# A three-layer attention/FFN block on eight cores: weights of the first projection in k, q and v parts, dequantisation step 0 ahead of k's transposes, residuals added inside open PSUM groups

## Chip, cores and metric

The kernel runs on the 8 cores of one Trainium2 chip. Each core takes one half of one of four sequences of 512 tokens and needs nothing from another core. The time is the device time of the slowest core in microseconds (us); lower is better.

## What is computed

```python
x = x + attn_a(layernorm(x))   # linear attention with decay per head, blocks of 64, 16 heads of 16
x = x + ffn(layernorm(x))      # 256 -> 1024 -> 256, weights 4-bit with scales per 64, plus rank 16
x = x + attn_b(layernorm(x))   # rotary, random sine/cosine features, heads mixed per token
x = x + ffn(layernorm(x))      # the same weights again
# attn_a: q, k, v = split(x @ Wqkv + bqkv); per block: scores = (q k^T) * decay; o = scores v + (q * q_decay) S
#         S = block_decay * S + (k * k_decay)^T v; return o @ Wout + bout
# ffn: w_up = ((w_up_q - 7.5) * scale).T + lora_a @ lora_b, likewise w_down; relu between
```

x is (4, 512, 256) in float32.

## The kernel before, in words

A core's tokens lie in four tiles (slots) of 128 rows: two of its own and two of the other half, which attention A needs as keys. The five engines each run one hand-written list of instructions; semaphores alone order the work between them. Nearly every matmul operand is split in a rounded high part (fp32r, cast by ACT) and a low part (the rest, subtracted on POOL or DVE), and each product is three matmuls.

**Start (0 to about 25 us).** SP issues the loads one after another: x, then Wqkv in two halves by rows (`qkv_in0`, 384 KB, all of q, k and v for the first 128 features; `qkv_in1` for the other 128), with the small `vec` between, then tables, the low-rank and scale weights `lora`, the quantised `up_q`, masks, `row`, and more. DVE normalises x, PE transposes it into T[0] and T[1], and ACT copies each to `xT_hi` (L510, two halves); between the two, ACT casts the second half of Wqkv (L513). PE then projects k, then q, transposes k (L1172), does `part(0)` of the dequantisation (L1127: the scale matmul; L1128: the low-rank product) and projects v in two pairs of slots. On DVE, in order: `sel_r` (L738), the two low parts of `lora` (L744, 1024 and 512 columns; the line is of form out = (a * column) + b with both tensors in SBUF), `part(0)` (L751, L759), four `k_dec` (L771), four `v_pad` (L779), `part(1)`. On POOL: the low parts of Wqkv (L393, six of 256 columns, the last held back until DVE has finished `lora`), the causal mask times decay (L408, waits for ACT's exponentials L525 and for a table), then q times the head masks (L416, two instructions). Scores cannot begin before `part(1)` is whole, and PE's `part(2)` (the L1127 that follows) waits for the same.

**The mixing stage of attention B (about 79 to 90 us).** The down projection of the other half's tile ends in T[0] (`ffn_down("0o")`). DVE and POOL form products per token for two token tiles t (L293), and PE sums and turns them with matmuls against a permuted identity (L1388): SUMS[t][g] for two groups g, eight k each. ACT (L656) and DVE (L1008) then spread each sum into eight head places with a mask, one head per ACT instruction, the two taking turns on a bank; PE gathers the spread tiles (L1405) and the output projection (L1094, L1098) follows. The residual of x enters as `xres` by one matmul with the identity for each tile (L1395), for which DVE first adds the bias to T[0] (L1014). `keep_busy` is matmul work without use of the result.

Of the kernel before, what the change touches and what calls it, by code (L numbers as in the profile page):

```python
# [24 lines left out]
P = 128  # L25
# [130 lines left out]
def hybrid_block(nc, x, wqkv, wout, wb, wo, up_q, dn_q, lora, cols, rows, table, table2, out):  # L156
    with ExitStack() as ctx:
# [15 lines left out]
        qkv_f, qkv_hi, qkv_lo = sb("qkv_f", [P, KT, 3 * D]), sb("qkv_hi", [P, KT, 3 * D], F32R), sb("qkv_lo", [P, KT, 3 * D], F32R)  # L173
        wb_f, wb_hi, wb_lo = (t[:, :, 0:WB] for t in (qkv_f, qkv_hi, qkv_lo))
# [61 lines left out]
        for n in ("ident_in table_in masks_in x_in0 x_in1 x_in2 qkv_in0 qkv_in1 vec_in row_in lora_in up_in dn_in out_in wb_in wo_in table2_in moved_in0 moved_in1 "  # L236
# [3 lines left out]
                  "scores_ready probs_ready pv_done o_ready o_hi o_lo attn_out xb0 xb1 xb2 xb3 x1_ready x2_ready x2_oth "  # L240
# [39 lines left out]
        SPREAD_ACT, POOL_HEADS = 3, 6  # L280
        WARM_START, WARM_PHASES, WARM_LAST = 2, 3, 13
# [74 lines left out]
        def _(sp):  # L356
            sp.dma_start(xin[:, 0:2, :], x[:, 0:2, :]).then_inc(s["x_in0"], 16)
            sp.dma_start(xin[:, 2:4, :], x[:, 2:4, :]).then_inc(s["x_in1"], 16)
            sp.dma_start(qkv_f[:, 0, :], wqkv[:, 0, :]).then_inc(s["qkv_in0"], 16)
            sp.dma_start(vec[:], cols).then_inc(s["vec_in"], 16)  # L360
            sp.dma_start(qkv_f[:, 1, :], wqkv[:, 1, :]).then_inc(s["qkv_in1"], 16)
# [9 lines left out]
            sp.wait_ge(s["qkv_lo"], 6)  # L371
# [15 lines left out]
        def _(pool):  # L387
# [3 lines left out]
            def qkv_low(kt, c0, c1):  # L391
                pool.wait_ge(s["qkv_hi"], kt + 1)
                pool.tensor_tensor(qkv_lo[:, kt, c0:c1], qkv_f[:, kt, c0:c1], low(qkv_hi[:, kt, c0:c1]), ALU.subtract).then_inc(s["qkv_lo"], 1)  # L393
# [94 lines left out]
        def _(act):  # L488
# [17 lines left out]
            act.wait_ge(s["qkv_in0"], 16)  # L506
            act.activation(qkv_hi[:, 0, :], qkv_f[:, 0, :], ACT.Copy).then_inc(s["qkv_hi"], 1)
# [143 lines left out]

            act.wait_ge(s["mix_ready"], 4)
            for t, heads in ((0, range(HG)), (1, range(SPREAD_ACT))):
                act.wait_ge(s["otr_ready"], 2 * t + 2)
                for hh in heads:
                    act.activation(spread_out(1, t, hh, hh + 1).squeeze(2), SUMS[t][1][:, 0:P].rearrange("p (c m) -> p c m", c=HD), ACT.Copy,  # L656
# [12 lines left out]
        def _(dve):  # L669
# [70 lines left out]

            dve.wait_ge(s["lora_hi"], 1)
            dve.wait_ge(s["table_in"], 16)
            for first, (c0, c1) in enumerate(((0, HID), (HID, L_ALL))):
                dve.scalar_tensor_tensor(out=lora_r[:, c0:c1], in0=low(lora_r[:, c0:c1]), scalar=cst[:, C_LOW + first:C_LOW + first + 1], in1=lora_f[:, c0:c1],  # L744
                                         op0=ALU.mult, op1=ALU.add).then_inc(s["lora_lo"], 1)
# [747 lines left out]
```

## Time and profile before

| | us |
|---|---|
| median of 3 timed runs | 113.88 (113.6 to 113.93) |
| the profiled execution's own time | 113.2 |
| span of its slowest core, core 1 | 111.1 |
| spans of all cores | 109.7 to 111.1 |
| PE busy, of the span | 101.8 (92%) |
| DVE / ACT / POOL busy | 74.6 / 51.2 / 42.3 |

The span runs from a core's first to its last instruction; 2.1 us lie around it. TensorE's granted clock is 0.996 to 1.000 on all cores.

### The profile page before, as it was taken

What the parts mean: (1) busy time and instruction counts of PE and PEld (TensorE: products, weight loads), DVE (VectorE), ACT (ScalarE), POOL (GpSimd) and SP (SyncE); (2) the same over time, 40 slices, a digit from 0 to 9 for tenths busy, and PEclk for the clock granted to TensorE, in tenths of its full rate; (3) what the DMA queues carried; (4) which work ended last, traced back from release to release, by engine and by line L of the source; (5) the groups of instructions that cost most, each with busy time, mean ns of one, the idle gap of its engine ahead of it and who ended that gap; (6) DMA issues with size and microseconds to landing.
All of it is one profiled execution on the core that took longest, in us unless ns stands there. A gap on an engine that the chain in (4) does not pass through costs nothing.

```text
span 111.1 us, 2167 instructions; the slowest of 8 cores (109.7 to 111.1 us)
## 1 busy us (share of the span) xinstructions
PE 101.8 (92%) x844; PEld 85.3 (77%) x844; DVE 74.6 (67%) x179; ACT 51.2 (46%) x120; POOL 42.3 (38%) x40
## 2 busy tenths in 40 slices
PE   0976899959999999899999999999999999999990
PEld 0435789946426766499999999999999879799990
DVE  0395673979999798994555754949999837724211
ACT  4045999999503403545331343516977321242100
POOL 7002848979607996444980420000381000000000
DMA  2999999980000200000000110000000000000011
GB/s 27 277 251 298 321 247 247 356 303 22 3 0 3 66 28 6 0 0 6 0 0 0 24 23 6 0 0 0 0 9 0 0 0 6 0 0 0 0 53 47
DMA packets 3034, 7.30 MB, mean 66 GB/s; under 512 B 464, under 2 KB 1360, under 8 KB 2768
## 3 DMA queue, kind: packets, MB, share of 16 engines
q1 hardware_dynamic: 2880, 7.09, 22.0%
q8 instruction: 7, 0.11, 0.4%
q10 hardware_dynamic: 144, 0.07, 0.3%
q14 instruction: 3, 0.02, 0.1%
HBM read 6.76 MB, written 0.26 MB: 63 GB/s over the span
## 4 chain that ended last, share of the span: by engine, by line
PE 75%; DVE 10%; DMA 7%; issue 2%; ACT 2%; SPq 1%; DVEq 0%
PE bank L1040 9%; PE bank L1039 9%; PE bank L1038 9%; PE bank L1206 8%; DMA qkv_f<-wqkv 7%; PE bank L1388 6%; PE bank L1053 4%; PE bank L1078 3%; PE bank L1221 3%; PE bank L1164 3%; PE bank L1354 2%; PE bank L1073 2%; PE bank L1074 2%; PE bank L1277 2%; PE bank L1230 2%
## 5 line engine op out<-in xcount | busy, mean ns | idle before, releaser
L1206 PE MATMUL bank<-q_heads,kT 128*128 128x512 f32 x24 | 12.1, 605 | 0.0
L597 ACT ACTIVATE h_hi<-bank 128x512 fp32r<-128x512 f32 x10 | 6.0, 600 | 12.6 <-PE bank L1040 10.8
L1038 PE MATMUL bank<-dn_hi,h_hi 128*128 128x256 f32 x40 | 11.4, 286 | 0.0
L1039 PE MATMUL bank<-dn_hi,h_lows 128*128 128x256 f32 x40 | 11.3, 282 | 0.0
L344 DVE SCALAR_TENSOR_TENSOR h_lows<-bank,h_hi 128x512 fp32r<-128x512 f32 x10 | 6.8, 688 | 6.6 <-ACT h_hi L597 6.6
L1040 PE MATMUL bank<-dn_lo,h_hi 128*128 128x256 f32 x40 | 11.2, 281 | 0.0
L1038 PE MATMUL bank<-xT_hi,up_hi 128*128 128x256 f32 (+1 forms) x36 | 10.1, 279 | 0.0
L1039 PE MATMUL bank<-xT_hi,up_lo 128*128 128x256 f32 (+1 forms) x36 | 10.0, 279 | 0.0
L1040 PE MATMUL bank<-xT_lo,up_hi 128*128 128x256 f32 (+1 forms) x36 | 10.0, 278 | 0.0
L393 POOL TENSOR_TENSOR qkv_lo<-qkv_f,qkv_hi 128x256 fp32r<-128x256 f32 x6 | 5.1, 878 | 10.0 <-DVE xn L695 6.8
L277 DVE TENSOR_TENSOR attending<-bank,decay 128x512 f32<-128x512 f32 x12 | 8.0, 683 | 0.2
L492 ACT ACTIVATE rs_t<-mv,eps 128x2 f32<-128x2 f32 (+1 forms) x6 | 1.8, 296 | 13.6 <-DVE mv L686 9.1
L1040 PEld LDWEIGHTS bank<-dn_lo,h_hi 128*128 128x128 f32 x40 | 7.6, 189 | 0.0
L293 POOL TENSOR_TENSOR decay<-up_f,after 128x512 f32<-128x512 f32 x2 | 2.1, 1055 | 14.3 <-DVE up_f L972 14.3
L1039 PEld LDWEIGHTS bank<-dn_hi,h_lows 128*128 128x128 f32 x40 | 7.5, 188 | 0.0
L1038 PEld LDWEIGHTS bank<-dn_hi,h_hi 128*128 128x128 f32 x40 | 7.5, 188 | 0.0
L445 POOL TENSOR_TENSOR dn_lo<-dn_f,dn_hi 128x512 fp32r<-128x512 f32 x4 | 5.1, 1285 | 5.6 <-ACT dn_hi L557 3.5
L1053 PE MATMUL bank<-v_pad 128*128 128x512 f32 (+1 forms) x6 | 4.6, 946 | 2.6 <-POOL v_pad L389 2.6
L1038 PEld LDWEIGHTS bank<-xT_hi,up_hi 128*128 128x128 f32 x36 | 6.8, 190 | 0.1
L1039 PEld LDWEIGHTS bank<-xT_hi,up_lo 128*128 128x128 f32 x36 | 6.8, 189 | 0.1
L1040 PEld LDWEIGHTS bank<-xT_lo,up_hi 128*128 128x128 f32 x36 | 6.8, 190 | 0.0
L699 DVE TENSOR_TENSOR xT_lo<-bank,xT_hi 128x512 fp32r<-128x512 f32 (+1 forms) x6 | 3.9, 646 | 4.3 <-ACT xT_hi L510 2.0
(200 smaller groups left out, 290.5 us busy)
## 6 DMA issues: line engine op xcount, KB each, us to landing
up_f<-up_q SPq DMA_DIRECT2D x1, 1024.0 KB, 12.6
dn_f<-dn_q SPq DMA_DIRECT2D x1, 1024.0 KB, 16.0
qkv_f<-wqkv SPq DMA_DIRECT2D x2, 384.0 KB, 6.9
attending<-lora SPq DMA_DIRECT2D x1, 768.0 KB, 9.6
row<-rows SPq DMA_DIRECT2D x1, 576.0 KB, 14.2
xin<-x SPq DMA_DIRECT2D x2, 256.0 KB, 4.0
qkv_f<-wb SPq DMA_DIRECT2D x1, 512.0 KB, 7.6
cst<-table SPq DMA_DIRECT2D x1, 320.0 KB, 7.7
```

What stands on the lines that cost most here:

```text
L277: return dve.tensor_tensor(probs[:, i % 4, :].rearrange("p (h q) -> p h q", h=nh), S[i % 2][:, :].rearrange("p (h q) -> p h q", h=nh), dec ...
L344: dve.scalar_tensor_tensor(out=dst, in0=ps, scalar=0.0, in1=low(h_hi[:, ms, cols_]), op0=ALU.max, op1=ALU.subtract).then_inc(s[f"h_lo{k}"], 1)
L393: pool.tensor_tensor(qkv_lo[:, kt, c0:c1], qkv_f[:, kt, c0:c1], low(qkv_hi[:, kt, c0:c1]), ALU.subtract).then_inc(s["qkv_lo"], 1)
L445: pool.tensor_tensor(PARTS_LO[4 + i], PARTS[4 + i], low(PARTS_HI[4 + i]), ALU.subtract).then_inc(s["dn_lo"], 1)
L597: act.activation(h_hi[:, ms, cols_], ps, ACT.Relu).then_inc(s[f"h_hi{k}"], 1)
L699: dve.tensor_tensor(xT_lo[:, :, dst], ps, low(xT_hi[:, :, dst]), ALU.subtract).then_inc(s[f"lo{k}"], 1)
L1038: pe.matmul(ps, a_hi, b_hi, start=start, stop=False)
L1039: pe.matmul(ps, a_lo, b_hi, start=False, stop=False)
L1040: return pe.matmul(ps, a_hi, b_lo, start=False, stop=stop)
L1053: pe.matmul(ps[:, 0:operand.shape[1]], operand[:, 0:P], operand, start=True, stop=True)
L1206: pe.matmul(S[i % 2][:, :], slot_keys(kT[:, g, :], sl), q_heads[:, g, h0:h0 + nh, QSLICE[sl]], start=True, stop=True).then_inc(s["scores_r ...
L1388: ins = pe.matmul(SUMS[t][g][:, 0:P], prod[t][:, c0:c0 + P], by_place, start=k == 0, stop=step == len(steps) - 1 and k == ks[-1])
```

## The change

Wqkv is laid out in three parts, k, q, v, each [128, 2, 256] and 256 KB, and loaded by three transfers (k, q, `vec`, v). ACT casts k, copies the first half of xT, casts q, copies the second half, casts v. POOL makes three low parts of 512 columns, and no longer waits for `lora` before the last. ACT's cast of `lora` and DVE's low part of it are split: 1280 columns at the old place, and the last 256 later, on ACT behind kT, on DVE between the last `v_pad` and `part(1)`. On PE, v's first pair and `part(0)` come ahead of k's transposes, v's second pair behind them.

In the mixing stage T[0] stays an open accumulation group: PE adds xbias to it by one matmul with the identity, and opens T[1] with a matmul whose result ACT then overwrites with `xres`. These two stand in place of the three `keep_busy` matmuls; the two L1395 matmuls and DVE's L1014 go. The sums of t = 1 are ordered by group: g = 0 up to k = 5, then k = 0, 1 of g = 1, then k = 6, 7 of g = 0, then the rest of g = 1. Four of the eight heads of (g 0, t 1) move from DVE to ACT, and DVE takes its four after them.

```diff
-            sp.dma_start(qkv_f[:, 0, :], wqkv[:, 0, :]).then_inc(s["qkv_in0"], 16)
+            sp.dma_start(qkv_f[:, PART_K], wqkv[:, PART_K]).then_inc(s["k_in"], 16)
+            sp.dma_start(qkv_f[:, PART_Q], wqkv[:, PART_Q]).then_inc(s["q_in"], 16)
             sp.dma_start(vec[:], cols).then_inc(s["vec_in"], 16)
-            sp.dma_start(qkv_f[:, 1, :], wqkv[:, 1, :]).then_inc(s["qkv_in1"], 16)
+            sp.dma_start(qkv_f[:, PART_V], wqkv[:, PART_V]).then_inc(s["v_in"], 16)
...
             pool.wait_ge(s["xn0"], SLOTS)
-            qkv_low(0, D, 2 * D)
-            qkv_low(1, D, 2 * D)
-            qkv_low(0, 0, D)
-            qkv_low(1, 0, D)
-            qkv_low(0, 2 * D, 3 * D)
+            qkv_low(PART_K)
+            qkv_low(PART_Q)
+            qkv_low(PART_V)
             pool.wait_ge(s["lora_lo"], 2)
-            qkv_low(1, 2 * D, 3 * D)
...
+            act.wait_ge(s["k_in"], 16)
+            act.activation(qkv_hi[:, PART_K], qkv_f[:, PART_K], ACT.Copy).then_inc(s["qkv_hi"], 1)
             for half in range(2):
                 act.wait_ge(s["tr0"], half + 1)
                 act.activation(xT_hi[:, :, half * 2 * P:(half + 1) * 2 * P], features(T[half]), ACT.Copy).then_inc(s["hi0"], 1)
-                if half == 0:
-                    act.wait_ge(s["qkv_in1"], 16)
-                    act.activation(qkv_hi[:, 1, :], qkv_f[:, 1, :], ACT.Copy).then_inc(s["qkv_hi"], 1)
+                act.wait_ge(s["v_in" if half else "q_in"], 16)
+                act.activation(qkv_hi[:, PART_Q + half], qkv_f[:, PART_Q + half], ACT.Copy).then_inc(s["qkv_hi"], 1)
...
-            act.activation(lora_r, lora_f, ACT.Copy).then_inc(s["lora_hi"], 1)
+            act.activation(lora_r[:, 0:HID + D], lora_f[:, 0:HID + D], ACT.Copy).then_inc(s["lora_hi"], 1)
             for m in range(KT):
...
+            act.activation(lora_r[:, HID + D:L_ALL], lora_f[:, HID + D:L_ALL], ACT.Copy).then_inc(s["lora_hi"], 1)
             decays(3, HG).then_inc(s["exps"], 1)
...
+            lora_low(0, 0, HID)
+            lora_low(1, HID, HID + D)
...
+            dve.wait_ge(s["lora_hi"], 2)
+            lora_low(1, HID + D, L_ALL)
             part(1)
...
+            act.activation(T[1][:, 0:D], xres[:, 1, :], ACT.Copy).then_inc(s["x2_own"], 1)
             act.wait_ge(s["mix_ready"], 4)
-            for t, heads in ((0, range(HG)), (1, range(SPREAD_ACT))):
+            for g, t, heads in ((1, 0, range(HG)), (0, 1, range(SPREAD_DVE, HG)), (1, 1, range(SPREAD_ACT))):
...
-            for g, t, h0, c0, c1 in ((0, 0, 0, 0, HD), (0, 1, 0, 0, HG), (0, 1, 0, HG, HD), (1, 1, SPREAD_ACT, 0, HD)):
+            for g, t, h0, h1 in ((0, 0, 0, HG), (0, 1, 0, SPREAD_DVE), (1, 1, SPREAD_ACT, HG)):
+                dve.wait_ge(s["otr_ready"], 2 if t == 0 else 3 + g)
+                if t:
+                    dve.wait_ge(s["spread_act"], 2 * HG - SPREAD_DVE + SPREAD_ACT if g else 2 * HG - SPREAD_DVE)
...
-            keep_busy(S[0], WARM_PHASES)
+            pe.wait_ge(s["xb1"], 3)
+            pe.matmul(T[0][:, 0:D], ident, xbias[:, 2, :], start=False, stop=False)
...
+            keep_busy(T[1], 1, cst[:, 0:D], stop=False).then_inc(s["res_free"], 1)
...
+            pe.wait_ge(s["prod_dve"], 3)
+            sums(1, 0, (0, 1))
+            pe.wait_ge(s["prod_pool"], 3)
+            sums(1, 0, (2, 3))
+            pe.wait_ge(s["prod_dve"], 4)
+            sums(1, 0, (4, 5))
+            sums(1, 1, (0, 1))
+            pe.wait_ge(s["prod_dve"], 5)
+            sums(1, 0, (6, 7)).then_inc(s["otr_ready"], 1)
+            sums(1, 1, range(2, HKV)).then_inc(s["otr_ready"], 1)
-            for t in range(2):
-                pe.matmul(T[t][:, 0:D], ident, xres[:, t, :], start=True, stop=False)
```

## Rows read from the trace of the kernel before

**Rows 1.** The first line of the page, and the spans by core.
```profile
span 111.1 us, 2167 instructions; the slowest of 8 cores (109.7 to 111.1 us)
core 1: 111.1 us, clock 1.000
```

**Rows 2.** Timeline of core 1, start: start us, length us, engine, line, operation.
```profile
9.07 0.76 PE L1047 MATMUL bank<-cst,xn 128*128 128x128 f32 x4 [0.24 <-DVE xn L695]
10.61 0.84 ACT L513 ACTIVATE qkv_hi<-qkv_f 128x768 fp32r<-128x768 f32 x1 [1.37 <-DMA qkv_f<-wqkv]
11.35 0.58 ACT L510 ACTIVATE xT_hi<-bank 128x512 fp32r<-128x512 f32 x1
17.02 1.02 PEld L1172 LDWEIGHTS bank<-cst,kT 128*128 128x128 f32 x8
18.36 0.19 PEld L1038 LDWEIGHTS bank<-qkv_hi,xT_hi 128*128 128x128 f32 x1
...
21.34 0.19 PEld L1127 LDWEIGHTS bank<-h_lows,sel_r 128*128 128x128 f32 x1
```

**Rows 3.** Timeline of core 1, from dequantisation part 0 to part 2.
```profile
18.63 0.69 DVE L751 SCALAR_TENSOR_TENSOR up_f<-up_f,bank 128x512 f32<-128x512 int32 x1 [1.69 <-PE bank L1127]
22.68 0.68 DVE L751 SCALAR_TENSOR_TENSOR up_f<-up_f,bank 128x512 f32<-128x512 int32 x1
24.30 0.47 PE L1127 MATMUL bank<-h_lows,sel_r 128*128 128x512 f32 x1 [1.25 <-DVE up_f L759]
```

**Rows 4.** Line L744 on core 0: durations in ns, shortest, median, longest.
```profile
L744 DVE SCALAR_TENSOR_TENSOR h_lows<-h_lows,cst,attending x2: 745/1016/1286, 14.3 to 15.5; 128x1024 fp32r<-128x1024 f32 x1, 128x512 fp32r<-128x512 f32 x1
```

**Rows 5.** Timelines of cores 0, 1 and 5, a pair of rows each.
```profile
10.56 3.68 POOL L393 TENSOR_TENSOR qkv_lo<-qkv_f,qkv_hi 128x256 fp32r<-128x256 f32 x4 [0.42 <-ACT qkv_hi L513]
14.33 1.95 DVE L744 SCALAR_TENSOR_TENSOR h_lows<-h_lows,cst,attending 128x1024 fp32r<-128x1024 f32 x2 [1.39 <-ACT h_lows L530]
...
11.53 3.68 POOL L393 TENSOR_TENSOR qkv_lo<-qkv_f,qkv_hi 128x256 fp32r<-128x256 f32 x4 [1.37 <-ACT qkv_hi L513]
14.72 2.23 DVE L744 SCALAR_TENSOR_TENSOR h_lows<-h_lows,cst,attending 128x1024 fp32r<-128x1024 f32 x2 [0.81 <-ACT h_lows L530]
...
11.29 3.68 POOL L393 TENSOR_TENSOR qkv_lo<-qkv_f,qkv_hi 128x256 fp32r<-128x256 f32 x4 [1.70 <-ACT qkv_hi L513]
14.59 2.12 DVE L744 SCALAR_TENSOR_TENSOR h_lows<-h_lows,cst,attending 128x1024 fp32r<-128x1024 f32 x2 [0.92 <-ACT h_lows L530]
```

**Rows 6.** Timeline of core 1: ACT's exponentials and POOL behind them.
```profile
15.72 1.57 ACT L525 ACTIVATE decay<-cst,nslope 128x128 f32<-128x128 f32 x5
17.72 2.40 POOL L408 TENSOR_TENSOR decay<-decay,cst 128x1024 f32<-128x1024 f32 x1
20.07 2.75 POOL L416 TENSOR_TENSOR q_heads<-qT,cst 128x1536 f32<-128x1536 f32 x1
```

**Rows 7.** Timeline of core 3: ACT's exponentials and DVE's part 1.
```profile
16.36 1.57 ACT L525 ACTIVATE decay<-cst,nslope 128x128 f32<-128x128 f32 x5
22.08 0.68 DVE L751 SCALAR_TENSOR_TENSOR up_f<-up_f,bank 128x512 f32<-128x512 int32 x1
```

**Rows 8.** Timeline of core 1, mixing stage.
```profile
82.03 1.42 PEld L1388 LDWEIGHTS bank<-cst,decay 128*128 128x128 f32 x12 [0.15 <-DVE decay L293]
83.36 3.65 PEld L1388 LDWEIGHTS bank<-cst,attending 128*128 128x128 f32 x32
83.90 1.28 DVE L293 TENSOR_TENSOR attending<-up_f,bank 128x512 f32<-128x512 f32 x2
86.93 0.73 PEld L1395 LDWEIGHTS bank<-after,cst 128*128 128x128 f32 x4
87.24 0.88 ACT L656 ACTIVATE v_pad<-bank,cst 128x128 f32<-128x128 f32 x3 [1.24 <-PE bank L1388]
88.23 0.82 DVE L1008 TENSOR_TENSOR v_pad<-bank,cst 128x640 f32<-128x640 f32 x1
```

**Rows 9.** The chain that ended last on core 1: start us, us, what.
```profile
87.20 0.87 PE bank L1395 x4
```

More of the change, by code:

```diff
@@ L739, in _, with lora_low @@
                               ALU.mult, ALU.add).then_inc(s["sel_r"], 1)
+            def lora_low(second, c0, c1):
+                dve.scalar_tensor_tensor(out=lora_r[:, c0:c1], in0=low(lora_r[:, c0:c1]), scalar=cst[:, C_LOW + second:C_LOW + second + 1], in1=lora_f[:, c0:c1],
+                                         op0=ALU.mult, op1=ALU.add).then_inc(s["lora_lo"], 1)
             dve.wait_ge(s["lora_hi"], 1)
             dve.wait_ge(s["table_in"], 16)
-            for first, (c0, c1) in enumerate(((0, HID), (HID, L_ALL))):
-                dve.scalar_tensor_tensor(out=lora_r[:, c0:c1], in0=low(lora_r[:, c0:c1]), scalar=cst[:, C_LOW + first:C_LOW + first + 1], in1=lora_f[:, c0:c1],
-                                         op0=ALU.mult, op1=ALU.add).then_inc(s["lora_lo"], 1)
+            lora_low(0, 0, HID)
+            lora_low(1, HID, HID + D)
             def part_scaled(i):
@@ L1048, in transposes, with keep_busy @@
                 ins.then_inc(s[f"tr{k}"], 1)
-            def keep_busy(ps, n, operand=ident):
+            def keep_busy(ps, n, operand=ident, stop=True):
                 for _ in range(n):
-                    pe.matmul(ps[:, 0:operand.shape[1]], operand[:, 0:P], operand, start=True, stop=True)
+                    ins = pe.matmul(ps[:, 0:operand.shape[1]], operand[:, 0:P], operand, start=True, stop=stop)
+                return ins
             def others_transposes():
@@ L1161, in _ @@
                     if w is qkv_lo:
[L1162 removed]
+                        pe.wait_ge(s["qkv_lo"], 2)
                     for kt in range(KT):
[L1164 removed]
+                        ins = pe.matmul(O[m][:, :], w[:, PART_Q, kt, m * P:(m + 1) * P], t[:, kt, :], start=kt == 0 and t is xT_hi and w is qkv_hi,
                                         stop=w is qkv_lo and kt == KT - 1)
                 ins.then_inc(s["q_proj"], 1)
[L1167 to L1175 removed]
+            pe.wait_ge(s["qkv_hi"], 3)
+            pe.wait_ge(s["qkv_lo"], 3)
             for pair in range(2):
                 for j in range(2):
[L1178 removed]
+                    ins = tok(T[pair][:, j * D:(j + 1) * D], xT_hi, xT_lo, tile(2 * pair + j), qkv_hi[:, PART_V], qkv_lo[:, PART_V], 0, D)
                 ins.then_inc(s["v_proj"], 1)
+                if pair == 0:
+                    part(0)
+                    pe.wait_ge(s["kT_ready"], 2)
+                    for sl in range(SLOTS):
+                        for g in range(KT):
+                            ins = pe.transpose(M[sl // 2][:, sl % 2 * D + g * P:sl % 2 * D + (g + 1) * P], slot_keys(kT[:, g, :], sl), ident)
+                        if sl % 2:
+                            ins.then_inc(s["k_tr"], 1)
             part(1)
@@ L1317, in ffn_down @@
                         h_low = h_lo_oth[:, m, :] if k == "0o" else h_lo_own[:, m, tile(t)]
-                        ins = three(o[:, 0:D], (h_hi[:, m, tile(t)], h_low), (dn_hi[:, m, :], dn_lo[:, m, :]), m == 0, m == HT - 1)
+                        ins = three(o[:, 0:D], (h_hi[:, m, tile(t)], h_low), (dn_hi[:, m, :], dn_lo[:, m, :]), m == 0, m == HT - 1 and k != "0o")
                     ins.then_inc(s[f"down_done{k}"], 1)
@@ L1392, in _ @@
-            pe.wait_ge(s["xb2"], 1)
-            pe.wait_ge(s["x2_oth"], 1)
-            for t in range(2):
-                pe.matmul(T[t][:, 0:D], ident, xres[:, t, :], start=True, stop=False)
-            for g in range(KT):
-                if g:
-                    pe.wait_ge(s["spread_act"], HG + SPREAD_ACT)
+            pe.wait_ge(s["xb1"], 3)
+            pe.matmul(T[0][:, 0:D], ident, xbias[:, 2, :], start=False, stop=False)
+            pe.wait_ge(s["norm_sq"], 1)
+            pe.wait_ge(s["masks_in"], 16)
@@ new lines, in _, with sums @@
+            keep_busy(T[1], 1, cst[:, 0:D], stop=False).then_inc(s["res_free"], 1)
+            by_place = cst[:, C_BY_PLACE:C_BY_PLACE + P]
+            def sums(t, g, ks):
+                for k in ks:
+                    c0 = k * D + g * P
+                    ins = pe.matmul(SUMS[t][g][:, 0:P], prod[t][:, c0:c0 + P], by_place, start=k == 0, stop=k == 7 - (t == 0))
+                return ins
+            for sem, n, ks in (("prod_dve", 1, (0, 1)), ("prod_pool", 1, (2, 3)), ("prod_dve", 2, (4, 5))):
+                pe.wait_ge(s[sem], n)
+                for g in range(KT):
+                    sums(0, g, ks)
@@ L1400, in _ @@
+            for g in range(KT):
+                pe.wait_ge(s["spread_act"], 2 * HG - SPREAD_DVE + (SPREAD_ACT if g else 0))
+                pe.wait_ge(s["spread_dve"], 2 + g)
                 for kt in range(KT):
-                    pe.wait_ge(s["spread_dve"], 4 if g else 2 + kt)
                     for par in range(2):
```

90 lines of the change are left out of this document (33 added, 57 removed).

## The prediction

> **What bounds the kernel now.** I read the page first: PE is busy for most of a span of 111.1 us, and the slowest core is core 1 [rows 1]. Then the chain that ended last. It runs over PE almost throughout from 24 us on, but before that it goes through a wait that no engine can shorten: ACT sat idle 1.37 us until the second half of Wqkv had landed at 10.61, and only behind that cast came the second half of xT at 11.35 [rows 2]. From there it goes through k's and q's projections, k's transposes, dequantisation step 0, and then DVE alone up to part 1, whose end lets PE start part 2 at 24.30 after 1.25 us of idle time [rows 3]. Third, the timelines of the other cores, to see whether this stage sets how the cores differ: on core 3 the same DVE instruction starts at 22.08 instead of 22.68 [rows 3, 7]. Behind part 2 I take the work as rigid: PE, fed by DVE, sets the pace, and ACT and POOL have gaps of microseconds. So the start is worth what it moves part 2, and the mixing stage what it moves its own last gather.
>
> **Start, the removed wait.** q's part needs 512 KB of weights landed instead of 768, so I expect it well before 10.61, when the last of the 768 had landed: a third of them less, at the pace of the start some 1 to 2 us. ACT then casts q behind the first half of xT and copies the second half as soon as PE's transposes of tiles 2 and 3 are done, 9.07 + 0.76 = 9.83, with a release about 9.87 [rows 2]. It started at 11.35: 1.48 us earlier. k's low part is then one POOL instruction of 512 columns, released by the last normalised tile (as the transposes at 9.07 are, so about 9.4); two of 256 took 3.68 / 2 = 1.84 when queued [rows 5], so it ends by 11.3 at the latest. PE needs it after the four products on the second half of xT, near 11.0: 0 to 0.3 us late, and I take 0.
>
> **Start, the reordering.** The 24 matmuls of v took 21.34 - 18.36 = 2.98, a pair of slots 1.49; the eight transposes took 18.36 - 17.02 less the two matmuls of part 0, 1.00 [rows 2]. Putting 1.49 in front of part 0 instead of 1.00 costs 0.49. DVE reaches part 0 at 18.63 - 1.48 + 0.49 = 17.64 and, with the same work behind it (22.68 - 18.63 = 4.05), the end of the last v_pad at 21.69 instead of 22.68 [rows 3]: 0.99 earlier.
>
> **Start, the added low part.** The new instruction has the form of L744. Of 1024 columns it took 1.286 us, of 512 0.745 [rows 4], so 0.54 per 512 columns: 256 columns are 0.745 - 0.27 = 0.475, some 0.40 from start to start. With 0.40 alone the gain would be 0.99 - 0.40 = 0.59.
>
> But it has two tensors in SBUF, and POOL is at work. Core 0 shows the pair of L744 alone, 1.95 us, since POOL had ended at 10.56 + 3.68 = 14.24, before 14.33. On core 1 POOL ended at 15.21, 0.49 into the pair, and the pair took 2.23, 0.28 longer. On core 5 POOL ended at 14.97, 0.38 into it, and the pair took 2.12, 0.17 longer [rows 5]. Both fit one reading: DVE stands still until 0.21 before the end of POOL's recorded instruction. DVE's part instructions, with one operand in PSUM, show nothing of the kind: 0.69 and 0.68 us at 18.63 and 22.68 [rows 3], both under POOL's mask work [rows 6]. In the old order both L744 were over before the masks began, and POOL's last L393 was even held behind them.
>
> The Trainium skill says the same of the cause (SBUF — State Buffer, Who interferes with whom): a DVE instruction with two SBUF inputs against a GpSimd instruction that reads SBUF is blocked whole, by whichever was issued first. By that rule the sum is the one below; without it, it would be a gain.
>
> What POOL does at 21.69: the causal mask lasts 20.07 - 17.72 = 2.35 to the next start, then q times head masks 2.75 [rows 6]. The causal mask waits for ACT's exponentials, done at 15.72 + 1.57 = 17.29, which depend on lora's arrival and don't move (the split of the cast adds perhaps 0.1). With the last L393 gone from in front, the mask starts at 17.29, the head masks run 19.64 to 22.39. Core 1: DVE is let through at 22.39 - 0.21 = 22.18, part 1 starts at 22.58, against 22.68 before. Of 0.99 us gained, 0.89 is given back.
>
> Core 3, where lora came later: exponentials done at 16.36 + 1.57 = 17.93 [rows 7], head masks end at 17.93 + 2.35 + 2.75 = 23.03, part 1 at 23.03 - 0.21 + 0.40 = 23.22 against 22.08, 1.14 later. Part 2 follows part 1 by 24.30 - 22.68 = 1.62 [rows 3]: 24.84 on core 3, against the slowest before, 24.30. So the slowest core changes, and the stage loses 0.54. DVE's own arrival doesn't matter as long as it falls within that POOL instruction.
>
> SP issues one more transfer, so later loads are issued about 0.45 us later, but the queue is behind from 5 us on and the bytes are the same: between 0 and 0.45, taken as 0. The `wb` transfer goes out earlier, behind everything: nothing.
>
> **Mixing stage.** Sums: 32 weight loads of t = 1 start 83.36, the next ones 86.93, 0.1116 each [rows 8]. In front, three keep_busy matmuls (six passes, 0.67) give way to two of 256 columns; L1395's four passes took 0.87 [rows 9], so 0.20 more, of which the idle 0.15 in front of 82.03 takes most: 0.05 late, t = 1 starts at 83.41. In the new order PE asks for DVE's product with k = 4, 5 after 8 passes, at 84.30, instead of after 16. DVE's two products take 1.28 from 83.90, the first done at 84.58 [rows 8], plus 0.05 release: a new wait of 0.33. Then 24 passes, 2.68: the sums end at 87.31 instead of 86.93, 0.38 late. Removing L1395 (0.87) and L1014 pays only where PE is the last to arrive at the gather of g = 1. It isn't: the path is last sum, three ACT heads (87.24, 0.88), then DVE's five heads (88.23, 0.82) [rows 8], all unchanged and 0.38 late. The four heads moved to ACT start near 86.3, end near 87.4, and ACT waits for the last sum until 87.6, so they are hidden by 0.2; above 1.3 us they would push the end. PE's gather of g = 0 then ends about 0.2 before g = 1 can start. Cost of the stage: +0.38; bounds 0 (the product in time) to 0.6 (heads late too).
>
> **Sum.** +0.54 + 0.38 = +0.92 on core 3 as the slowest; if its lateness is not there, -0.10 + 0.38 = +0.28 on core 1. One core of eight tends to be late, so I take +0.9. Against the profiled execution: 113.2 becomes 114.1, a span of 112.0. The median shown is 0.7 above that execution, and moves alike: 113.88 + 0.9 = 114.8.
>
> **Rivals.** Times are 113.88 plus the sum. (1) DVE isn't blocked, or slips through: lora's low part costs 0.40 and the stage gains 0.59; with the sums' new wait it comes to -0.21, 113.7. For it: on the page nothing shows an instruction of 256 columns beside a POOL instruction of 2.75. Against it: two cores with one and the same offset. It decides at a block of 0.19 us for core 1: with less the stage covers the 0.38. Chance 0.18. (2) Not slower: not blocked, and the sums end in time since the product is ready or PE arrives later: -0.59, 113.3. Against it, 0.28 us between asking and ready is more than the release. Chance 0.10. (3) The block is there but lora comes evenly on all cores or the sums lose nothing: between -0.1 and +0.4, 114.0. Chance 0.12. (4) q's part lands as late as the second half did, 10.61: ACT, which takes things in order, then holds the second half of xT until about 11.1, and 0.24 is gained instead of 1.48. Then 0.24 - 0.49 - 0.40 loses 0.65 on core 1 even unblocked, +1.03 with the sums: 114.9. For it, the arrival on core 1. It hurts from 9.4 on. Chance 0.05.
>
> **Numbers.** The forecast has 0.55. Its own range is 114.3 to 115.3: 0.2 below for a lora that isn't as late, 0.5 above for later loads. To hold 8 in 10 the range reaches down over (3) and (1): 113.5 to 115.3. No change means within 0.3% (0.34 us), about what a measurement of this kernel can tell. Faster: (2) with 0.10 and half of (1), 0.09: 0.19. The same: the rest of (1), 0.09, and 0.08 of (3): 0.17. Slower: forecast, (4) and 0.04 of (3): 0.64.
>
> **What would show it.** In the profile after: ACT's second xT copy at about 9.9 on core 1 and no ACT wait for q; DVE's 256-column low part lasting about 1 us (core 1) to 1.8 us instead of 0.475, ending with POOL's first L416 instruction; PE idle about 0.3 us within the sums of t = 1, waiting for DVE; the last gather about 0.4 later measured from the end of the down projection; and a core with late lora as the slowest. I am wrong if the low part lasts 0.5 us, or if POOL isn't within the head masks when DVE comes to it.

## The result

The changed kernel is slower: 117.33 us median of five runs (116.5 to 117.58) against 113.93 (113.6 to 117.79) for the kernel before, run beside it. The ratio is 1.026, 95% interval 1.0205 to 1.0321. The forecast was 114.8 with a range up to 115.3, so the direction was right and the size was not: some 3.4 us were lost where 0.9 were expected. The ratios in this document leave out, on both sides, executions well above the fastest of their kernel, most of them with one core at half clock for some 10 us in mid-kernel.

The line numbers below are those of the kernel each fence belongs to. In the changed kernel L744 is the low part of `lora`, L756 and L764 are DVE's two steps of a dequantisation part, L1132 and L1133 are PE's two matmuls of one, L1194 the state products, L1213 the scores, L415 POOL's head masks and L1392 the sums of the mixing stage.

The page of the changed kernel, its first line and the granted TensorE clock in 40 equal slices (tenths, 9 is full). The page is that of the slowest core, core 7:

```profile
span 115.6 us, 2158 instructions; the slowest of 8 cores (111.5 to 115.6 us)
...
PEclk9997699996799999999999999999999999999999
```

The spans and mean granted clocks by core, in the same execution:

```profile
core 0: 111.9 us, clock 0.999
core 1: 114.3 us, clock 0.985
core 2: 113.4 us, clock 0.985
core 3: 111.5 us, clock 1.000
core 4: 113.9 us, clock 0.985
core 5: 115.2 us, clock 0.970
core 6: 115.1 us, clock 0.970
core 7: 115.6 us, clock 0.970
```

Before, core 1 stood at 111.1 with a clock of 1.000 [rows 1], and no core was below 0.996. Now only the two cores with a clock of 0.999 and more are anywhere near that. The clock column is the finding. A mean of 0.985 looks like nothing, but a mean hides where the loss sits. Core 1 in slices of 1 us (length, PE's busy time with its instructions, granted clock, DMA's share, GB/s):

```profile
26.00:27.00 1.00, 1.00 (x9) 0.86 0.07 26
27.00:28.00 1.00, 1.00 (x4) 0.50 0.00 0
28.00:29.00 1.00, 1.00 (x3) 0.50 0.00 0
29.00:30.00 1.00, 1.00 (x3) 0.50 0.00 0
30.00:31.00 1.00, 1.00 (x4) 0.94 0.03 8
```

For (0.14 + 0.50 + 0.50 + 0.50 + 0.06) / 0.50 = 3.4 us PE ran at 0.50 of its clock, 1.2 GHz instead of 2.4, and it was busy all that time. I call this a fall. Cores 2 and 4 have one like it; core 5 has one twice as long (24.2 to 31.0); cores 6 and 7 have two, at 10 to 13 and at 27 to 31; cores 0 and 3 have none. On core 5 the clock was down before part 2 began, while PE still stood idle (its slice of 24 to 25 us, then its first matmul behind the wait):

```profile
24.00:25.00 1.00, 0.00 (x0) 0.60 0.93 291
```

```profile
25.26 0.76 PE L1132 MATMUL bank<-h_lows,sel_r 128*128 128x512 f32 x1 [2.78 <-DVE up_f L764]
```

What went ahead of the fall on core 1 is in its timeline (start us, length us, engine, line, operation, idle time ahead and its releaser):

```profile
20.89 2.74 POOL L415 TENSOR_TENSOR q_heads<-qT,cst 128x1536 f32<-128x1536 f32 x1
21.93 1.97 DVE L744 SCALAR_TENSOR_TENSOR h_lows<-h_lows,cst,attending 128x256 fp32r<-128x256 f32 x1
25.45 0.48 PE L1132 MATMUL bank<-h_lows,sel_r 128*128 128x512 f32 x1 [3.14 <-DVE up_f L764]
...
27.03 3.42 PE L1213 MATMUL bank<-q_heads,kT 128*128 128x512 f32 x4
...
30.75 1.88 PE L1213 MATMUL bank<-q_heads,kT 128*128 128x512 f32 x4
```

The low part took 1.97 us instead of 0.475, and part 2 began at 25.45 instead of 24.30, after 3.14 us of idle time instead of 1.25 [rows 3]. Then four matmuls of the scores took 3.42 us; in the next group, at 30.75, with the clock back, four took 1.88.

Core 3, whose clock stayed up, shows the start of the stage (compare [rows 2, 7]; the weights are now cast at L506 and L511, and xT is copied at L509):

```profile
9.04 0.62 ACT L511 ACTIVATE qkv_hi<-qkv_f 128x512 fp32r<-128x512 f32 x1
9.77 0.60 ACT L509 ACTIVATE xT_hi<-bank 128x512 fp32r<-128x512 f32 x1
...
21.69 1.10 DVE L744 SCALAR_TENSOR_TENSOR h_lows<-h_lows,cst,attending 128x256 fp32r<-128x256 f32 x1
22.71 0.68 DVE L756 SCALAR_TENSOR_TENSOR up_f<-up_f,bank 128x512 f32<-128x512 int32 x1
...
24.33 0.47 PE L1132 MATMUL bank<-h_lows,sel_r 128*128 128x512 f32 x1 [2.27 <-DVE up_f L764]
```

Here ACT waits for no weights, and the second xT copy comes at 9.77. On core 1 it comes at 9.47, but behind it ACT waits for v's weights, and then for `lora`:

```profile
11.33 0.63 ACT L511 ACTIVATE qkv_hi<-qkv_f 128x512 fp32r<-128x512 f32 x1 [1.26 <-DMA qkv_f<-wqkv]
...
14.17 1.27 ACT L528 ACTIVATE h_lows<-attending 128x1280 fp32r<-128x1280 f32 x1 [0.83 <-DMA attending<-lora]
```

The cast of `lora` had begun there at 13.21 in the kernel before.

The mixing stage on core 1, in answer to [rows 8]:

```profile
86.24 0.97 PEld L1392 LDWEIGHTS bank<-cst,attending 128*128 128x128 f32 x8
...
87.52 2.75 PEld L1392 LDWEIGHTS bank<-cst,attending 128*128 128x128 f32 x24 [0.30 <-DVE attending L294]
...
90.50 0.88 ACT L658 ACTIVATE v_pad<-bank,cst 128x128 f32<-128x128 f32 x3 [0.20 <-PE bank L1392]
```

From the first weight load of t = 1 to ACT's last three heads it is 90.50 - 86.24 = 4.26 us, and it was 87.24 - 83.36 = 3.88: 0.38 more, 0.30 of it a wait for DVE's product.

### The profile page after: what moved, and what is told of

Its sections match the earlier page's. It is cut to its first block, busy times and chain, and to the rows that moved or that the text cites. A ratio compares the mean times of both kernels' runs of the same rounds, so it can differ in the third digit from the quotient of the medians.

```text
span 115.6 us, 2158 instructions; the slowest of 8 cores (111.5 to 115.6 us)
## 1 busy us (share of the span) xinstructions
PE 103.5 (90%) x836; PEld 87.1 (75%) x836; DVE 74.9 (65%) x178; ACT 53.3 (46%) x127; POOL 41.8 (36%) x37
## 4 chain that ended last, share of the span: by engine, by line
PE 65%; DVE 23%; DMA 4%; issue 4%; ACT 2%; DVEq 0%
PE bank L1213 8%; PE bank L1041 7%; PE bank L1042 7%; PE bank L1040 7%; DMA xin<-x 4%; PE bank L1055 4%; PE bank L1081 3%; PE bank L1392 3%; PE bank L1228 3%; PE bank L1170 2%; PE bank L1361 2%; PE bank L1076 2%; DVE v_pad L305 2%; PE bank L1049 2%; PE bank L1284 2%
## 5 line engine op out<-in xcount | busy, mean ns | idle before, releaser
L1213 PE MATMUL bank<-q_heads,kT 128*128 128x512 f32 x24 | 12.6, 630 | 0.0
L395 POOL TENSOR_TENSOR qkv_lo<-qkv_f,qkv_hi 128x512 fp32r<-128x512 f32 x3 | 4.6, 1567 | 7.5 <-DVE xn L697 7.5
L556 ACT ACTIVATE up_hi<-up_f 128x512 fp32r<-128x512 f32 x4 | 2.4, 624 | 9.0 <-DVE up_f L764 9.0
```

The lines of the kernel that those rows point to most:

```text
L395: pool.tensor_tensor(qkv_lo[:, part], qkv_f[:, part], low(qkv_hi[:, part]), ALU.subtract).then_inc(s["qkv_lo"], 1)
L1213: pe.matmul(S[i % 2][:, :], slot_keys(kT[:, g, :], sl), q_heads[:, g, h0:h0 + nh, QSLICE[sl]], start=True, stop=True).then_inc(s["scores_r ...
```

## The experiments

Two theories stood against each other from the first. **A**: the low part in DVE's chain lengthens PE's idle time ahead of part 2, and behind that wait PE's clock falls; the fall, not the delay, is most of the loss. **Its rivals**: the reordering of k and v, the mixing stage, or the plain delay of DVE's chain are what costs. The time is that of the slowest of eight cores, and a fall is an event on one core. So I read two numbers from the executions that a ratio rests on (for the changed kernel, from all five): the span of cores whose mean clock stayed at 0.99 or above, and how many cores fell. A fall is counted here by the mean clock alone; where in the kernel it lies is known only for the one traced execution of each version.

| kernel | ratio to before | median | cores without a fall: median span | cores with a fall |
|---|---|---|---|---|
| before (59 executions) | 1 | | 110.3 | 48 of 472 (111.5) |
| changed (5) | 1.026 [1.0205, 1.0321] | 117.33 | 111.5 | 37 of 40 (113.85; 15 of them below 0.98: 114.9) |
| start part alone | 1.024 [1.0176, 1.0301] | 116.95 | 111.2 | 25 of 32 |
| mixing stage alone | 1.002 [0.9979, 1.0055] | 114.13 | 110.5 | 10 of 56 |
| split of `lora` alone | 1.030 [1.0223, 1.0366] | 117.18 | 111.45 | 16 of 24 |
| changed, `lora` whole | 0.997 [0.993, 1.0015] | 113.85 | 110.5 | 18 of 80 |
| changed, low part behind part 1 | 1.004 [1.0014, 1.0063] | 114.09 | 110.8 | 14 of 64 |
| changed, PE kept busy in the wait | 1.006 [1.0012, 1.0103] | 116.32 | 111.6 | 1 of 40 |
| changed, six short head masks | 1.030 [1.0275, 1.033] | 116.81 | 110.95 | 16 of 24 |
| start, `lora` whole | 1.000 [0.9962, 1.0032] | 114.02 | 110.1 | 16 of 80 |
| the same, PE kept busy in the wait | 1.001 [0.998, 1.0049] | 116.13 | 110.1 | 5 of 40 |
| the same, two more dummies at the start | 0.996 [0.994, 0.9986] | 113.40 | 111.0 | 0 of 56 |
| the same, one more at the start | 0.989 [0.9819, 0.9955] | 114.38 | 110.25 | 0 of 24 |
| before, PE kept busy in the wait | 0.998 [0.9948, 1.0013] | 114.06 | 110.4 | 7 of 56 |

Three things limit this table. The runs come from three chips, and the cores without a fall of the kernel before stand at 110.3, 110.4 and 110.1 on them (the last is the chip of "one more at the start"), so spans of different versions compare only to 0.3 us. The changed kernel's 111.5 is the median of three cores. And the medians hold all executions, also those with one core at a mean clock of 0.956 or less: these are 23 of 91 of the kernel before, 2 of 46 of the versions with the new start and no dummy matmuls in the wait, and 24 of 52 of the versions with dummies there. The one that was traced has its half clock from 71 to 82 us. Whether the dummies bring it on was not tested, and the ratios are silent on it.

**Lora whole.** The low part goes back in front, the rest of the change stays.

```diff
-            lora_low(1, HID, HID + D)
+            lora_low(1, HID, L_ALL)
...
-            dve.wait_ge(s["lora_hi"], 2)
-            lora_low(1, HID + D, L_ALL)
             part(1)
```

> The changed kernel with lora's cast and low part whole again at their old place (nothing stands between the last v_pad and part 1 on DVE); all else changed. Theory A (the late low part is blocked under POOL's head masks, and the wait it makes for PE ahead of part 2 is what lets the clock fall): part 1 starts about 1 us earlier than in the changed kernel, PE's idle time ahead of part 2 falls from 2.1 to 3.1 us to about 1.5, the granted clock stays at or near 1.00 on most cores from 24 to 31 us, and the time comes down from 117.3 to about 113.7 (before, 113.9, less 0.6 in the start, plus 0.4 in the sums). Rival B (the clock falls because PE idles at the very start, where the changed kernel has fewer warming matmuls): the clock still falls on most cores, and the time is 115 or more.

Measured 113.85 (113.47 to 114.56), ratio 0.997: all of the 3.4 us came back once the last 256 columns were cast and lowered with the rest. PE's idle time ahead of part 2 was 1.25 on every core, and part 2 began at 23.1 to 23.8 on seven of them. The falls didn't vanish: 18 of 80 cores. In the traced execution three cores fell behind the 1.25 us and one at the start. So the low part is needed for most falls, and isn't their only cause.

**PE kept busy in the wait.** The changed kernel, with nine dummy matmuls in PE's idle time.

```diff
                 if sl == 1:
+                    pe.wait_ge(s["qT_ready"], 2)
+                    keep_busy(O[0], 9)
                     part(2)
```

> The changed kernel with nine more warming matmuls (18 passes, 2.0 us) on PE, put between the first two k-v products and part 2, where PE now waits for DVE. The block on DVE stays. Theory A: the low part of lora still lasts 0.9 to 1.6 us, but the clock no longer falls from 24 to 31 us; what is left of the 3.4 us is the block and the sums, so about 114.6 to 115. Rival B: the clock falls as before, 117.

This is the run that parts the clock from the delay: the low part is still blocked (0.73 to 1.55 us over the cores), only PE's idle time is filled, down to 0.71 us or less. Ratio 1.006 instead of 1.026. In the profile no core fell behind the wait; the one with a fall (core 7, 113.0) had it at 9 to 14 us. Core 1, PE and then its clock in the slices shown above for the changed kernel:

```profile
21.79 2.17 PE L1055 MATMUL bank<-cst 128*128 128x128 f32 x18
24.67 0.47 PE L1132 MATMUL bank<-h_lows,sel_r 128*128 128x512 f32 x1 [0.71 <-DVE up_f L764]
```

```profile
26.00:27.00 1.00, 1.00 (x6) 1.00 0.05 13
27.00:28.00 1.00, 1.00 (x4) 1.00 0.00 0
28.00:29.00 1.00, 1.00 (x4) 1.00 0.03 8
29.00:30.00 1.00, 1.00 (x3) 1.00 0.00 0
```

Cores without a fall span 111.6 (39 cores), the same as in the changed kernel (111.5, three cores). The dummies give back the clock and nothing else, so the delay itself is 111.5 - 110.3 = 1.2 us.

**The mixing stage alone**, on the kernel before.

```diff
-            keep_busy(S[0], WARM_PHASES)
+            pe.matmul(T[0][:, 0:D], ident, xbias[:, 2, :], start=False, stop=False)
+            keep_busy(T[1], 1, cst[:, 0:D], stop=False).then_inc(s["res_free"], 1)
...
-                pe.matmul(T[t][:, 0:D], ident, xres[:, t, :], start=True, stop=False)
```

> The kernel before with the mixing stage of the change alone (residuals in open groups, new order of the sums, heads moved to ACT). My prediction's step: +0.38 us, so 114.3, with PE idle 0.33 us in the sums of t = 1 and the clock at 1.00. Rival: the waiting PE lets the clock fall in the stage, +1 us or more; or the removed matmuls pay and it is 0.3 faster.

Ratio 1.002, not told from nothing. The wait is there (0.30 us on core 1, as in the whole change), and cores without a fall stand at 110.5 against 110.3. Between the two versions of the start with `lora` whole, with and without the mixing stage, it is 110.5 against 110.1, though on two chips. So some 0.2 to 0.4 us.

**The start alone**: the weights' parts, the order of v and k, and the split of `lora`, with the mixing stage as before.

```diff
-            sp.dma_start(qkv_f[:, 0, :], wqkv[:, 0, :]).then_inc(s["qkv_in0"], 16)
+            sp.dma_start(qkv_f[:, PART_K], wqkv[:, PART_K]).then_inc(s["k_in"], 16)
+            sp.dma_start(qkv_f[:, PART_Q], wqkv[:, PART_Q]).then_inc(s["q_in"], 16)
...
+            dve.wait_ge(s["lora_hi"], 2)
+            lora_low(1, HID + D, L_ALL)
             part(1)
...
+                if pair == 0:
+                    part(0)
+                    pe.wait_ge(s["kT_ready"], 2)
```

> The kernel before with the start of the change alone (parts of Wqkv, order of PE, lora's split). Theory A: all of the loss but 0.4 us is here: 116.5 to 117, clock at half between about 25 and 31 us on most cores. Rival: half or more of the loss comes from the mixing stage, then 115 or less.

Ratio 1.024: the start holds nearly all of the loss.

**The split of lora alone**, in the old order of weights, keys and values.

```diff
-            act.activation(lora_r, lora_f, ACT.Copy).then_inc(s["lora_hi"], 1)
+            act.activation(lora_r[:, 0:HID + D], lora_f[:, 0:HID + D], ACT.Copy).then_inc(s["lora_hi"], 1)
...
+            act.activation(lora_r[:, HID + D:L_ALL], lora_f[:, HID + D:L_ALL], ACT.Copy).then_inc(s["lora_hi"], 1)
...
+            dve.wait_ge(s["lora_hi"], 2)
+            lora_low(1, HID + D, L_ALL)
             part(1)
```

> This is the kernel before with one thing of the change alone: the cast and the low part of lora are split, with the last 256 columns' low part on VectorE directly ahead of part 1. The order of weights, keys and values is the old one. Theory A (block under GpSimd's head masks, then the clock): the low part takes 1.0 to 1.8 us instead of 0.48 on cores where the masks still run, PE's idle time ahead of part 2 grows from 1.25 to about 2.3 to 3.0 us, half of the cores or more show a granted clock of 0.50 for some us behind it, and the median is 115.5 to 117 us, 1.5 to 2.5% above before. Theory C (the reordering costs the time): 113.6 to 114.4 us. Theory D (only the lengthening of VectorE's chain counts, with no clock in it): before plus 0.5 to 1.0 us, 114.5 to 115.0, with the clock at 1.00 behind the wait.

Ratio 1.030: the split by itself costs all that the change costs. The reordering isn't to blame. Core 3 of this kernel, where DVE's part 1 started at 22.08 before [rows 7]:

```profile
20.35 4.37 POOL L416 TENSOR_TENSOR q_heads<-qT,cst 128x1536 f32<-128x1536 f32 x2
...
21.66 1.73 DVE L743 SCALAR_TENSOR_TENSOR h_lows<-h_lows,cst,attending 128x256 fp32r<-128x256 f32 x1
23.31 0.67 DVE L755 SCALAR_TENSOR_TENSOR up_f<-up_f,bank 128x512 f32<-128x512 int32 x1
...
24.92 0.77 PE L1135 MATMUL bank<-h_lows,sel_r 128*128 128x512 f32 x1 [2.90 <-DVE up_f L763]
```

The same instruction, blocked in the same way, and the first matmul behind the wait already at half clock (0.77 instead of 0.47). Five of the eight traced cores fell behind waits of 1.84 to 2.90 us.

**The low part behind part 1.** One line of the changed kernel moved.

```diff
-            dve.wait_ge(s["lora_hi"], 2)
-            lora_low(1, HID + D, L_ALL)
             part(1)
+            dve.wait_ge(s["lora_hi"], 2)
+            lora_low(1, HID + D, L_ALL)
```

> This is the changed kernel with VectorE's last low part of lora (128x256) put behind part 1 instead of ahead of it; everything else as changed. Theory A (the time is lost at one place: the low part stands blocked under GpSimd's head masks, PE's idle time ahead of part 2 grows to 2 to 3 us, and TensorE then runs 4 to 6 us at a granted clock of 0.50): part 2 begins about 0.9 us earlier than in the changed kernel (23.4 to 24.4 us), PE's idle time ahead of it is about 1.3 us as with lora whole, few or no cores show the fall at 24 to 31 us, and the median is 114.0 to 114.8 us. Theory B (the split costs its time wherever the low part stands, as its instruction has to be paid on VectorE before part 2 is scaled): the low part only moves, VectorE ends part 2 as late as before, and the time stays at 116 us or above. Theory C (the reordering of keys and values is what costs, not the low part): 117.3 us, unchanged.

Measured 114.09, ratio 1.004. Core 1:

```profile
20.20 4.17 POOL L415 TENSOR_TENSOR q_heads<-qT,cst 128x1536 f32<-128x1536 f32 x2
...
22.25 0.68 DVE L756 SCALAR_TENSOR_TENSOR up_f<-up_f,bank 128x512 f32<-128x512 int32 x1
...
23.63 1.02 DVE L744 SCALAR_TENSOR_TENSOR h_lows<-h_lows,cst,attending 128x256 fp32r<-128x256 f32 x1
...
23.86 0.47 PE L1132 MATMUL bank<-h_lows,sel_r 128*128 128x512 f32 x1 [1.25 <-DVE up_f L764]
```

The low part is still blocked (1.02 us), but nobody waits for it: part 1, which PE waits for, is ahead of it. The block costs by where it stands. Two of the eight traced cores still fell behind their 1.25 us.

**Six short head masks** on POOL instead of two long ones, to shorten the block.

```diff
-            for h0, h1 in ((0, 4), (4, POOL_HEADS)):
+            for h0, h1 in [(hh, hh + 1) for hh in range(POOL_HEADS)]:
...
-                    pe.wait_ge(s["mask_pool"], 1 if h0 + nh <= 4 else 2)
+                    pe.wait_ge(s["mask_pool"], 4 if h0 + nh <= 4 else 6)
```

> This is the changed kernel with GpSimd's head masks written as six instructions of one head (128x512) instead of two (four heads and two). The same elements are masked. Theory A (VectorE's instruction stands blocked until the GpSimd instruction that runs at its issue ends): the block now ends at the next end of a short instruction, so the low part takes 0.45 to 1.2 us on every core, the 0.91 to 1.57 us of the long masks are gone on most, part 2 begins 0.3 to 0.8 us earlier, and the median is 115 to 116.8 us, as PE's idle time ahead of part 2 is still above 1.25. Theory E (the two engines share the port element by element and the length of an instruction doesn't matter): the low part takes what it took, 0.9 to 1.6 us, and the time is 117.3 us or more, for the added instructions.

The low part took 0.53 to 1.00 us over the eight cores, median 0.78, against 0.56 to 1.97, median 1.34, with long masks. So the length of POOL's instruction does matter, and the theory in which it doesn't matter falls. But the time hardly moved, 116.81. Core 2:

```profile
20.01 4.93 POOL L415 TENSOR_TENSOR q_heads<-qT,cst 128x384 f32<-128x384 f32 x6
...
23.55 0.71 DVE L744 SCALAR_TENSOR_TENSOR h_lows<-h_lows,cst,attending 128x256 fp32r<-128x256 f32 x1
...
25.79 0.47 PE L1132 MATMUL bank<-h_lows,sel_r 128*128 128x512 f32 x1 [1.89 <-DVE up_f L764]
```

PE's idle time was 1.71 to 2.17 on all cores, and 16 of 24 cores fell. Most of the block was gone and most of the loss stayed: with the block or without it, an instruction in front of part 1 makes PE's wait longer than the 1.25 us it was. My expectation for this run held only just, at its upper edge.

**Versions without the split and the mixing stage.** First the reordering alone, without dummies; then five of them in the wait of 1.25 us; then also more dummies at the very start; and the five alone in the kernel before. The first has the edits of the start above with `lora_low(1, HID, L_ALL)` in front; the dummies are

```diff
                 if sl == 1:
+                    pe.wait_ge(s["qT_ready"], 2)
+                    keep_busy(O[0], 5)
                     part(2)
```

> The start of the changed kernel (k, q, v parts; v's first pair and part 0 ahead of k's transposes) with lora cast and lowered whole as before, and without the residuals in the mixing stage. No dummy matmuls are added. Theory A (the reordering is worth a few tenths on a core whose clock stays up, and PE's idle time of 1.25 us ahead of part 2 makes some cores fall): cores without a fall span 110.1 us as in the kernel with five dummy matmuls (110.3 to 110.4 before), one to two cores a run fall, and the median is 113.5 to 114.0, within 0.3% of before. Theory G (the reordering is worth its 0.99 us in full): 112.6 to 113.0.

> A version meant to beat both: the start of the changed kernel (weights as k, q and v, v's first pair and part 0 ahead of k's transposes), with lora cast and lowered whole as before, without the residuals in the mixing stage, and with five dummy matmuls on PE (as the kernel has them elsewhere) in its idle time ahead of part 2. Theory A: without the low part of lora in VectorE's chain part 2 begins at 23.1 to 23.8 us, 0.5 to 1.2 earlier than before; without PE's idle time of 1.25 us no core falls to a clock of 0.50 at 23 to 31 us; the median is 112.8 to 113.5 us, 0.4 to 1.2% faster than before. Theory F (the earlier start isn't kept, since a later wait of the stage sets the time): 113.6 to 114.2 us, within 0.3% of before.

> The kernel before, with five dummy matmuls on PE ahead of part 2 and nothing else. Theory A (the kernel before already loses to the clock in this place on a core now and then): cores without a fall span what they did, 110.3 to 110.4 us, the 0.8 to 0.9 cores with a fall in a run become fewer, and the median is 113.2 to 113.7, 0 to 0.4% faster. Theory I (its falls are all at the start, behind a late x): no change in their number, ratio 1.000 within 0.3%.

The reordering gave cores without a fall 110.1 instead of 110.3 (110.4 on the same chip) and no gain in the time. With dummies in the wait 5 of 40 cores fell, where 16 of 80 had, and the ratio stayed 1.001, against the expected gain of 0.4 to 1.2%; in the kernel before they changed nothing that can be told (0.998, 7 of 56). The traces show what the dummies do and what they don't: in the five versions that have them none of 40 cores fell behind the wait, and in the three with the new order and a bare wait of 1.25 us seven of 24 did. What is left is another fall. Where a core's x lands late, PE waits ahead of its transposes at the start; core 7 of the kernel with five dummies, span 111.8 against 109.6 to 110.3 on all cores but it and core 5:

```profile
8.37 0.74 PE L1048 MATMUL bank<-cst,xn 128*128 128x128 f32 x4 [1.52 <-DVE xn L693]
...
10.25 1.20 PE L1150 MATMUL bank<-xT_hi,qkv_hi 128*128 128x256 f32 x4
```

The four projections took 1.20 us there and 0.72 on core 0, where the wait had been 0.52. Not each such wait has a fall behind it (core 0 of the changed kernel waited 1.78 without one), and where the falls of the untraced executions lie is inferred. So the next two versions have more dummies at the start.

```diff
-        WARM_START, WARM_PHASES, WARM_LAST = 2, 3, 13
+        WARM_START, WARM_PHASES, WARM_LAST = 4, 3, 13
```

> The version with lora whole and five dummy matmuls ahead of part 2, and two more dummy matmuls (128x512) on PE at the very start, ahead of the transposes of x, where PE waited 1.52 us on the core whose x came late and fell to a clock of 0.50, and 0.5 us on the others. Theory A (this fall, on one of eight cores in most executions, is what hides the gain of that version: 111.8 to 112.2 us on the core that falls, 110.1 on the rest): no core or almost none falls at 9 to 14 us, all cores span 109.6 to 111, and the median is 112.7 to 113.3 us, 0.3 to 0.8% faster than before. Theory H (a core with a late x is late by its x alone, or the added matmuls delay the transposes on all): 113.5 to 114.2 us.

Two more: no fall on any of 56 cores, ratio 0.996. But the expectation missed in part, as both theories in it were true: PE was still at the dummies when x was ready, the transposes began at 8.5 to 9.6 instead of 7.1 to 8.4, and every core paid 0.9 us. Even so the kernel was a little faster (0.994 to 0.9986), since the slowest core counts.

> As the version with lora whole, five dummy matmuls ahead of part 2 and two more at the start, but with one more at the start instead of two. Two more kept every core's clock up and yet cost each core 0.9 us (110.1 to 111.0 on cores without a fall), since the transposes of x began at 8.5 to 9.6 us instead of 7.1 to 8.4. Theory A (both sizes scale with the number of dummies): cores without a fall span about 110.5, a fall is left on fewer than one core in a run, and the median is 112.9 to 113.4 us, 0.4 to 0.8% faster than before. Theory H (one is too few against a late x): the falls stay as with none, 1 core of 8 in a run, and the median is 113.5 to 114.0.

One more: a median span of 110.25 (about 110.5 had been expected) and no fall on any of 24 cores. These are three executions, 112.44 to 112.49 us, ratio 0.989 (0.9819 to 0.9955), on another chip than the other experiments. In them it beats both kernels. In the other three, 116.27 to 117.05 us, one core ran at a mean clock of 0.955 or 0.956, and the median of all six is 114.38, against 114.64 for the kernel before beside it. So the gain is likely and small, and six executions don't settle it. The shortest and the longest span by core in its profile:

```profile
core 4: 109.7 us, clock 0.996
...
core 6: 110.7 us, clock 1.000
```

## Why the prediction was right and where it was wrong

**The removed wait**: right for what it was priced at. No wait of ACT for q, the second xT copy at 9.47 on core 1, where 9.87 was forecast, and at 9.13 to 10.88 over the cores. The rival in which q lands late fell. The prediction did not look at the next wait: on core 1 ACT stood 1.26 us for v's weights behind that copy.

**The reordering**: too large. DVE was to arrive 0.99 us earlier. With `lora` whole, the one version in which nothing eats that lead, cores without a fall gained 0.2 us (110.1 against 110.3), and PE has a new idle time of 0.40 us ahead of the state products, waiting for `v_pad`. The low part of the changed kernel was issued at 21.15 to 23.72 us on the eight cores, where the forecast had 21.69 on core 1 (there it was 21.93). The lead was worked out on one core, and the arrival of x differs from core to core by more than the lead: the two latest, cores 6 and 7, are those whose clock had already fallen at the start.

**The block**: right, to 0.01 us on these three cores. The rule was: DVE stands still until 0.21 before POOL's recorded end, then 0.475. On core 1, POOL's first head-mask instruction ended at 20.89 + 2.74 = 23.63; the rule gives 23.63 - 0.21 + 0.475 = 23.90, and the low part ended at 21.93 + 1.97 = 23.90. Core 3: 19.77 + 2.74 - 0.21 + 0.475 = 22.78, and 21.69 + 1.10 = 22.79. On core 7 DVE came under the second instruction, and that one's end decided: 20.77 + 4.17 - 0.21 + 0.475 = 25.21, and 23.65 + 1.57 = 25.22. On the other five cores the rule holds to 0.03. The rule of the Trainium skill (SBUF — State Buffer, Who interferes with whom), a full block of a two-input DVE instruction by a GpSimd instruction that reads SBUF, agrees with these rows. The rival without a block fell.

**The start's delay**: the direction was right, the size short. Forecast +0.54 on the slowest core; cores without a fall lost 0.9 us in the start part alone (111.2 against 110.3). The end of the block was forecast too early: the head masks were to start at 19.64 on core 1, earlier than the 20.07 of before [rows 6], and started at 20.89 there, and at 19.77 to 20.89 over the cores. The causal mask ahead of them began at 18.52 on core 1 instead of 17.29, still held by ACT's exponentials, and the prediction had taken these as unmoved. They moved with `lora`: its cast began at 14.17 instead of 13.21 on core 1, one issue later and 0.6 us longer on its way (10.2 us instead of 9.6), while on core 3 it began at 13.04 instead of 13.83. The term for later loads, "between 0 and 0.45, taken as 0", was set too low for core 1. Part 2 began at 24.33 to 26.76, against 24.84 forecast for the slowest core.

**The mixing stage**: right. A wait of 0.33 for DVE's product was forecast and 0.30 measured, +0.38 forecast and 0.38 read in the stage; in the spans it is 0.2 to 0.4.

**The step that failed** is the sentence "Behind part 2 I take the work as rigid". It made the cost of the late part equal to its delay. The delay of all parts together came out at 1.2 us on a core without a fall, against the 0.92 forecast; that would have been about 115.1, inside the range. The rest is TensorE's clock: 37 of 40 cores fell to 0.50 for 3.4 us or more, and had spans of 113.85, 2.3 above the 111.5, or of 114.9, 3.4 above, where the fall was longer or came twice. One of the latter was the slowest in every execution (114.7 to 115.8), even where two cores were free of falls. So the profiled span grew by 4.5 (111.1 to 115.6), about 1.2 + 3.4. The medians moved by 3.4 only: the kernel before has falls of its own in its median, and 1.73 us lie around the longest span in the changed kernel's profiled execution, where 2.1 lay before. Most versions with the new start show that difference, and no run explains it. The prediction read the clock of the kernel before (0.996 to 1.000) as a fact of the chip and not of the schedule. The trace of before held a hint: PE's idle time of 1.25 us ahead of part 2 [rows 3] was PE's only one on that core from 18 to 27 us, and the change made it 1.73 to 3.14. The prediction listed who waits for the late part, and didn't ask what the waiting does to the engine that waits. No rival named it, so the range did not reach it. The Trainium skill (TensorE: Matmul & The Clock Gate, Part 1) says that a gate takes PE to half its clock when it has been idle, and gives the clock back after work; the levels of 0.50 and 1.00 in these rows agree, as do the runs with and without dummies.

What stays open: which wait makes a core fall. An idle time of 2.27 on core 3 and of 2.08 on core 0 of the changed kernel had none behind it, nor 2.84 and 2.85 on two cores with the split alone. Behind 1.25 us seven of 24 traced cores fell in the new order and none of 16 in the old one (the kernel before and the mixing stage alone, 1.02 to 1.25). In the new order another idle time of 0.40 goes ahead. Length alone doesn't decide, and no run here isolates the rest.

## What to carry to other kernels

An instruction in front of a part that PE waits for is priced twice: once by the delay, and once by what PE's longer idle time does to its clock. Look at the granted clock by slices and by core, not at its mean, and before putting work into such a chain ask if it can stand behind the part (here worth 2.2%) or if dummy matmuls can fill the wait. When the slowest of many cores sets the time, an event on one core in five can cancel a gain of tenths on the others, so count such events over all executions before costing tenths of a microsecond.

## What was not expected of the hardware

- A fall of the granted clock to 0.50 lasted 3.4 us in these traces, or 6.8, and went on while PE was fully busy. On core 5 it began in the wait itself. It adds some 2.3 us to a core's span in the changed kernel (113.85 against 111.5), 3.4 when long or double. Half of 3.4 us is 1.7; what the other 0.6 is, no run shows. In the kernel before it is 1.2 (111.5 against 110.3); the two falls that were traced with the old start and the whole `lora` lie at 9 to 14 us.
- Whether a core falls varies between cores and executions of one kernel: 10% of cores before, 18% with the mixing stage alone, 20 to 23% in versions with the new order and a wait of 1.25 us, 67 to 93% with waits of 1.6 us and more; falls at the start, behind a late x, are counted in all of these.
- Splitting a POOL instruction shortens the block on DVE (median 1.34 to 0.78 us) at a price of 0.6 us on POOL (4.93 instead of 4.35 us for the same elements).
- Each further dummy matmul ahead of x's transposes is a balance: none left falls on 5 of 40 cores, one and two left none (24 and 56 cores). Two cost 0.9 us a core (111.0 against 110.1). One cost 0.15 by the same sum (110.25), but on a chip where the kernel before stands 0.3 lower than on the others' (110.1 against 110.4), so it may be up to 0.45.
